# Edge masks kept in memory between two graph stages, and turned masks made by comparison

**Trace summary.** How to read it: one execution, slowest core, us unless ns; L and a number is a source line. 1 busy time by engine, 2 the same in 40 slices (tenths; PEclk the granted TensorE clock), 3 DMA queues, 4 the chain that set the end, 5 groups by cost and what they waited for, 6 DMA issues and landing times. The chain is left out here.

```text
span 4163.0 us, 59961 instructions
## 1 busy us (share of the span) xinstructions
PE 3220.3 (77%) x18623; PEld 2776.9 (67%) x18623; DVE 2484.4 (60%) x6587; ACT 1763.6 (42%) x4710; POOL 2298.2 (55%) x2269
## 2 busy tenths in 40 slices
PE   0269978989889768999568457878778887887887
PEld 0147767878777667888467446666666676666775
DVE  6445445666656552000474367777777777777775
ACT  0035534434444232333123255555555555555553
POOL 2167777777777402222450276666666666666660
PEclk9989989999999959999789778787787778778777
DMA  4163344444444315667454433333333333333330
GB/s 138 43 188 100 107 119 131 128 125 129 128 130 133 82 62 189 235 232 228 124 164 131 138 98 94 94 94 94 95 94 95 95 92 92 94 94 93 93 88 12
DMA packets 320772, 488.35 MB, mean 117 GB/s; under 512 B 55600, under 2 KB 242187, under 8 KB 320459
## 3 DMA queue, kind: packets, MB, share of 16 engines
q0 software_dynamic: 94752, 264.28, 22.8%
q1 hardware_dynamic: 225707, 220.27, 16.6%
HBM read 398.73 MB, written 85.63 MB: 116 GB/s over the span
## 5 line engine op out<-in xcount | busy, mean ns | idle before, releaser
L1831 POOL DMA_INDIRECT e_messages<-att_table,e_src x882 | 1044.7, 1184 | 293.0 <-issue 292.7
L764 POOL DMA_INDIRECT b_messages<-sup_table,e_src x882 | 888.9, 1008 | 275.2 <-issue 268.4
L965 PE MATMUL b_agg<-b_messages,b_spread 128*128 128x256 f32 x1764 | 432.4, 395 | 82.6 <-DMA b_messages<-sup_table,e_src 82.5
L965 PEld LDWEIGHTS b_agg<-b_messages,b_spread 128*128 128x128 f32 x1764 | 335.4, 198 | 134.2 <-issue 88.0
L2230 PE MATMUL e_aggps<-e_messages,e_spread 128*128 128x260 f32 x1764 | 403.2, 388 | 0.0
L2230 PEld LDWEIGHTS e_aggps<-e_messages,e_spread 128*128 128x128 f32 x1764 | 334.4, 192 | 50.0
L1333 POOL DMA_INDIRECT d_rows<-xe_table,slot_token x112 | 105.8, 945 | 409.1 <-PE d_turn L1373 259.3
L775 ACT ACTIVATE b_spread<-b_mask,e_weight 128x128 f32<-128x128 bf16 x882 | 267.4, 392 | 124.4 <-PE b_agg L965 122.6
L1362 DVE TENSOR_TENSOR d_y<-d_down,d_w 128x512 f32<-128x512 f32 x56 | 38.8, 692 | 387.0 <-PE d_down L1394 387.0
L2061 DVE TENSOR_TENSOR e_messages<-e_messages 128x2304 f32<-128x2304 f32 x98 | 247.8, 2567 | 0.0
L1394 PE MATMUL d_down<-d_w,d_hidden 128*128 128x256 f32 x896 | 202.5, 379 | 0.0
(11 more groups left out here) (442 smaller groups left out, 7475.2 us busy)
## 6 DMA issues: line engine op xcount, KB each, us to landing
d_w<-L_ffn_down SPq DMA_DIRECT2D x56, 640.0 KB, 5.0
d_w<-L_ffn_up SPq DMA_DIRECT2D x56, 514.0 KB, 3.9
conv<-c_conv SPq DMA_DIRECT2D x49, 384.0 KB, 2.9
e_conv<-conv SPq DMA_DIRECT2D x49, 384.0 KB, 3.6
y_table<-d_y SPq DMA_DIRECT2D x56, 256.0 KB, 2.1
b_messages<-sup_table,e_src POOLq DMA_INDIRECT x882, 2.8
e_messages<-att_table,e_src POOLq DMA_INDIRECT x882
att_table<-c_table SPq DMA_DIRECT2D x49, 134.0 KB, 2.0
```

Source lines behind the costliest of these rows:

```text
L764: pool.indirect_dma_start(messages[:, q % MSG, j, :], None, g.sup_table[:, :], bass.IndirectOffsetOnAxis(ap=g.e_src[:, e:e + 1], axis=0)). ...
L965: last = pe.matmul(agg_ps[t % 2][:, 0:D], spread[:, q % SPR, c % HALF, :], messages[:, q % MSG, c % HALF, :], start=j == 0, stop=j == STEP ...
L1831: pool.indirect_dma_start(messages[:, t % 3, j, :], None, g.att_table[:, :], bass.IndirectOffsetOnAxis(ap=g.e_src[:, t * STEPS + j:t * STE ...
```

**Starting point.**

- median of 3 runs: 4163.47 us (4163.21 to 4165.58)
- the profiled execution: 4164.72 us, span 4163.0 us
- busy share of the span: PE 77%, PE weight loads 67%, VectorE 60%, GpSimd 55%, ScalarE 42%
- 2700 to 3600 us, in the last stage: busy: PE 724.38, VectorE 697.82, GpSimd 591.06, ScalarE 499.03 us
- the same stretch: granted clock, DMA: 0.80 of full speed, busy share 0.34, 94 GB/s
- 350 to 950 us, in the first graph stage: busy: PE 534.42, GpSimd 462.45, VectorE 333.48, ScalarE 267.86 us
- the same stretch: granted clock, DMA: 0.95 of full speed, busy share 0.42, 121 GB/s

**Reference program.**

```python
def _L0_gnn_ref(input_feature, edge_src, edge_dst, edge_weight, weight, bias):
    support = input_feature @ weight
    msgs = support[edge_src] * edge_weight[:, None]
    output = jax.ops.segment_sum(msgs, edge_dst, num_segments=N_NODES)
    return output + bias

def _L1_gnn_ref(x, edge_index, W, att_src, att_dst, bias):
    ...
    xp = (x @ W).reshape(n, H, C)
    a_src = jnp.einsum('nhc,hc->nh', xp, att_src)
    a_dst = jnp.einsum('nhc,hc->nh', xp, att_dst)
    alpha = jax.nn.leaky_relu(a_src[src] + a_dst[dst], negative_slope=0.2)
    amax = jax.ops.segment_max(alpha, dst, num_segments=n)
    ...
    ex = jnp.exp(alpha - amax[dst])
    denom = jax.ops.segment_sum(ex, dst, num_segments=n)
    w = ex / denom[dst]
    msg = xp[src] * w[..., None]
    agg = jax.ops.segment_sum(msg, dst, num_segments=n)
    ...

x = x + _L0_gnn_ref(xn, ...) + _L0_mix_ref(...)
x = x + _L0_ffn_ref(...)
xn = _layernorm(x)
x = x + _L1_gnn_ref(xn, ...) + _L1_mix_ref(...)
x = x + _L1_ffn_ref(...)
```

**Change tried.** The first graph stage makes its masks in float32 instead of bfloat16 and stores each of them to memory, 98 stores of 590 KB; a mask buffer is written again only when its store is done. The stage of the second layer's projections turns the table of the edges' target positions once and stores it as one bfloat16 row of 2,304 numbers a tile. The last stage loads the float32 masks of a tile into one of three buffers and that row, broadcast to all partitions, into one of two. The sums read the loaded masks. The pick reads the upper half of each float32 number as bfloat16. The turned masks come from one comparison on VectorE of the broadcast row with each partition's number. The comparison, the cast, the 18 transposes and the three copies of the last stage are gone.

```diff
-DVE_ORDER = ("build@0 exponents@1 finish@2 scan@0 norm@3 ...
+DVE_ORDER = ("build@0 exponents@1 finish@2 turn_masks@0 scan@0 norm@3 ...
-ACT_ORDER = ("expand@1 rows@0 exps@1 st0@0 elu@2 xf_turned@3 st1@0 scale@0 square4@1 tanh@2 layer_1@3 st2@0 gates@3 ...
+ACT_ORDER = ("rows@0 exps@1 elu@2 xf_turned@3 scale@0 square4@1 tanh@2 layer_1@3 gates@3 ...
-PE_ORDER = ("scores@0 residual@1 turn_run@0 st0@0 turned@3 st1@0 layer_1@3 st2@0 pick@0 ...
+PE_ORDER = ("scores@0 residual@1 turn_run@0 turned@3 layer_1@3 pick@0 ...
...
 # first graph stage
-        mask = sb("b_mask", [P, MSK, HALF, P], BF16)
+        mask = sb("b_mask", [P, MSK, HALF, P])
...
+            def store_mask(q):
+                sp.wait_ge(s["mask_ready"], q + 1)
+                sp.dma_start(g.masks[q // 2, :, q % 2 * HALF * P:(q % 2 + 1) * HALF * P], mask[:, q % MSK, :, :].rearrange("p j n -> p (j n)")).then_inc(mask_out[q % MSK], 16)
...
                 if q >= MSK:
                     dve.wait_ge(s["spread_ready"], q - MSK + 1)
+                    dve.wait_ge(mask_out[q % MSK], 16 * (q // MSK))
...
 # projections of the second layer
+            sp.dma_start(g.rel.rearrange("(m k) (j n) -> (k j) m n", k=GROUP, n=P), rel[:, :, :]).then_inc(s["rel_out"], 16)
...
+            act.copy(rel[:, :, :], rel_ps[0:GW, 0:GROUP * P].rearrange("p (m n) -> p m n", m=GROUP)).then_inc(s["rel_ready"], 1)
...
+            for m in range(GROUP):
+                last = pe.transpose(rel_ps[0:GW, m * P:(m + 1) * P], dst_h[:, m * GW:(m + 1) * GW], ident_h[:, :])
...
 # last stage
+            def masks(t):
+                if t >= 3:
+                    sp.wait_ge(s["agg_done"], t - 2)
+                sp.dma_start(spread[:, t % 3, :, :].rearrange("p j n -> p (j n)"), g.masks[t, :, :]).then_inc(masks_in[t % 3], 16)
+
+            def nodes_of_edges(t):
+                if t >= 2:
+                    sp.wait_ge(s["spreadt_ready"], t - 1)
+                sp.dma_start(rel[:, t % 2, :], row(g.rel[t, :])).then_inc(rel_in[t % 2], 16)
...
-            def expand(t):
-                act.wait_ge(s["agg_done"], t)
-                act.wait_ge(s["spread_ready"], t + 1)
-                act.copy(spread[:, :, :], spread_h[:, t % 2, :, :]).then_inc(s["expanded"], 1)
...
             def build(t):
-                if t >= 2:
-                    dve.wait_ge(s["expanded"], t - 1)
-                dve.tensor_tensor(spread_h[:, t % 2, :, :], g.node[:, :].unsqueeze(1).broadcast_to([P, STEPS, P]), wide(edges(g.e_dst, t), P), ALU.is_equal).then_inc(s["spread_ready"], 1)
                 dve.tensor_copy(first[:, :, :], wide(edges(g.e_first, t), 4))
...
+            def turn_masks(t):
+                dve.wait_ge(s["fetched_done"], t)
+                dve.wait_ge(rel_in[t % 2], uses(t, 2))
+                dve.tensor_scalar(spread_t[:, :, :].rearrange("p j n -> p (j n)"), rel[:, t % 2, :], mine[:, 0:1], None, ALU.is_equal).then_inc(s["spreadt_ready"], 1)
...
             def pick(t):
-                pe.wait_ge(s["spread_ready"], t + 1)
+                pe.wait_ge(masks_in[t % 3], uses(t, 3))
                 pe.wait_ge(s["runh_ready"], t + 1)
                 for j in range(STEPS):
-                    last = pe.matmul(row_ps[:, j * 13:(j + 1) * 13], spread_h[:, t % 2, j, :], run_h[:, j, :], start=True, stop=True)
+                    upper = spread[:, t % 3, j, :].bitcast(BF16).rearrange("p (n two) -> p n two", two=2)[:, :, 1]
+                    last = pe.matmul(row_ps[:, j * 13:(j + 1) * 13], upper, run_h[:, j, :], start=True, stop=True)
```

More of the change, by code:

```diff
@@ L59 @@
 EARLY = 5
-DVE_ORDER = ("build@0 exponents@1 finish@2 scan@0 norm@3 tangent@1 scale@1 last_of_run@0 gate_1@3 sum_up@2 gate_2@3 "
+DVE_ORDER = ("build@0 exponents@1 finish@2 turn_masks@0 scan@0 norm@3 tangent@1 scale@1 last_of_run@0 gate_1@3 sum_up@2 gate_2@3 "
              "node_max@0 gate_3@3 weigh@3 attend@0 outputs@3")
-ACT_ORDER = ("expand@1 rows@0 exps@1 st0@0 elu@2 xf_turned@3 st1@0 scale@0 square4@1 tanh@2 layer_1@3 st2@0 gates@3 picks@0 relu@-1 "
+ACT_ORDER = ("rows@0 exps@1 elu@2 xf_turned@3 scale@0 square4@1 tanh@2 layer_1@3 gates@3 picks@0 relu@-1 "
              "ratios@3 layer_2@3 fetches@0 weights@3 hx_turned@3 square3@0 copies0@-1 mixed_turned@0 copies1@-1 square2@-1")
-PE_ORDER = ("scores@0 residual@1 turn_run@0 st0@0 turned@3 st1@0 layer_1@3 st2@0 pick@0 sums@1 layer_2@3 "
+PE_ORDER = ("scores@0 residual@1 turn_run@0 turned@3 layer_1@3 pick@0 sums@1 layer_2@3 "
             "lift0@-1 fetch@0 turn_weighed@3 outputs@3 turn_mixed@0 lift1@-1")
@@ L672, in layer0_graph_and_attention @@
         x_loaded = [sem("b_x_in" + str(b)) for b in range(3)]
+        mask_out = [sem("b_mask_out" + str(b)) for b in range(MSK)]
         xn_loaded, base_out, base_loaded = ([sem("b_" + n + str(b)) for b in range(2)] for n in ("xn_in", "base_out", "base_in"))
@@ L734, in load_base @@
                 sp.dma_start(base_in[:, i % 2, :], g.x_plus[at(i), :]).then_inc(base_loaded[i % 2], 16)
+            def store_mask(q):
+                sp.wait_ge(s["mask_ready"], q + 1)
+                sp.dma_start(g.masks[q // 2, :, q % 2 * HALF * P:(q % 2 + 1) * HALF * P], mask[:, q % MSK, :, :].rearrange("p j n -> p (j n)")).then_inc(mask_out[q % MSK], 16)
             for t in range(3):
                 load_x(t)
+            stored = 0
             for kind, i, begin, end in schedule():
@@ L744, in _ @@
                         load_xn(i + 1)
+                while stored < GROUPS and HALF * stored - BUILD_LEAD < max(end, 1):
+                    store_mask(stored)
+                    stored += 1
                 for t in tiles_done(begin, end):
@@ L749, in _ @@
                         load_x(t + 3)
+            for b in range(MSK):
+                sp.wait_ge(mask_out[b], 16 * sum(q % MSK == b for q in range(GROUPS)))
         @block.gpsimd
@@ L1425, in layer1_projections @@
         conv = sb("c_conv", [P, 2, 6, LOT, P])
+        GW = GROUP * STEPS
+        dst_h, ident_h, rel = sb("c_dsth", [P, T * STEPS], BF16), sb("c_identh", [P, P], BF16), sb("c_rel", [GW, GROUP, P], BF16)
+        rel_ps = ctx.enter_context(nc.psum_tensor("c_relps", [P, 1024], BF16))
         turned_ps = bank("c_turn")
@@ L1428, in layer1_projections @@
         names = ("weights valid_made clipped_ready logs_ready pair_ready turned_done pairt_ready projected table_made "
-                 "table_ready conv_ready stats_taken added x2_out").split()
+                 "table_ready conv_ready stats_taken added x2_out dsth_ready rel_turned rel_ready rel_out").split()
         s = {n: sem("c_" + n) for n in names}
@@ L1454, in step @@
                 sp.dma_start(g.conv[t:t + 1, :, :].rearrange("a (c p) n -> p (a c) n", p=P), conv[:, t // LOT % 2, :, t % LOT, :]).then_inc(conv_out[t // LOT % 2], 16)
+            sp.wait_ge(s["rel_ready"], 1)
+            sp.dma_start(g.rel.rearrange("(m k) (j n) -> (k j) m n", k=GROUP, n=P), rel[:, :, :]).then_inc(s["rel_out"], 16)
             for t in range(T):
                 step(t, t % 2)
+            sp.wait_ge(s["rel_out"], 16)
             sp.wait_ge(s["x2_out"], 16 * T)
@@ L1476, in _ @@
         def _(act):
+            act.wait_ge(s["rel_turned"], 1)
+            act.copy(rel[:, :, :], rel_ps[0:GW, 0:GROUP * P].rearrange("p (m n) -> p m n", m=GROUP)).then_inc(s["rel_ready"], 1)
             def logs(n):
@@ L1511, in _ @@
         def _(dve):
+            dve.tensor_copy(ident_h[:, :], g.ident[:, :])
+            dve.tensor_copy(dst_h[:, :], g.e_dst[:, :]).then_inc(s["dsth_ready"], 1)
             def norms(n):
@@ L1667, in step @@
                 last.then_inc(s["projected"], 1)
+            pe.wait_ge(s["dsth_ready"], 1)
+            for m in range(GROUP):
+                last = pe.transpose(rel_ps[0:GW, m * P:(m + 1) * P], dst_h[:, m * GW:(m + 1) * GW], ident_h[:, :])
+            last.then_inc(s["rel_turned"], 1)
             turn(0, 0)
@@ L1696, in layer1_outputs @@
         own = sb("e_own", [P, 4, TBL])
-        spread, spread_h, spread_t = sb("e_spread", [P, STEPS, P]), sb("e_spreadh", [P, 2, STEPS, P], BF16), sb("e_spreadt", [P, STEPS, P], BF16)
-        ident_h = sb("e_identh", [P, P], BF16)
+        spread, spread_t = sb("e_spread", [P, 3, STEPS, P]), sb("e_spreadt", [P, STEPS, P], BF16)
+        rel, mine = sb("e_rel", [P, 2, CAP], BF16), sb("e_mine", [P, 1])
         score, first = sb("e_score", [P, 2, STEPS, 4]), sb("e_first4", [P, STEPS, 4])
@@ L1740, in layer1_outputs @@
         x_rows = sb("e_xrows", [P, 4, D])
-        st_ps = bank("e_st", BF16)
         row_ps, fetch_ps, agg_ps, m_ps, f_ps = bank("e_rowps"), bank("e_fetchps"), bank("e_aggps"), [bank("e_m0"), bank("e_m1")], [bank("e_f0"), bank("e_f1")]
-        names = ("weights identh spread_ready expanded scores_ready turned_rows rows_ready "
-                 "run_ready run_turned st_done st_copied runh_ready picked_done picked_ready nodeh_ready fetched_done fetched_ready "
+        names = ("weights made spreadt_ready scores_ready turned_rows rows_ready "
```

(28 more changed lines are left out.)

**Outcome.** About level: a run takes 0.2% less time than it did.

The changed kernel takes 4156.57 us (18 runs, 4148.87 to 4159.99) beside 4164.06 us for the kernel before (18 runs, 4157.23 to 4168.85): a ratio of 0.998, with a 95% interval of 0.9973 to 0.9987. That is 7.5 us less, where 2.09 us of ScalarE's cast, 1.74 us of VectorE's comparison, 18 transposes and three copies a tile are gone. The profiled execution has a span of 4157.0 us (4163.0 before).

What follows compares the result with a forecast made beforehand. The prediction took a ring of waits across the engines, about 35 us a tile, to pace the last stage. It summed 4163 - 10 (transposes) + 17 (pick) + 3 (stores and row table) = 4173 us, range 4105 to 4210.

Steps and rivals of the forecast that it cites:

- its sign: Whole kernel: 4173 us against 4163, so slower; chances 0.43 slower, 0.25 within 0.2%, 0.32 faster.
- the removed work lay beside the ring: Last stage: removed mask build (2.55 us) and cast (2.09 us) lie off the ring of waits, becoming longer wait before the norm.
- The strongest case for the other side: Last stage: cast and scan, not roots, hold the ring in most tiles; 2 us a tile, 98 us go, giving 4065 us.
- the price of the pick: Last stage, TensorE: strided mask loads cost up to 190 ns instead of 96; 0.35 us a tile, 17 us added.
- the forecast of slower as the likeliest case: Whole kernel: chance 0.43 that the change makes it slower, against 0.32 faster and 0.25 within 0.2%.
- The gain of the steady state: Last stage: the last six removed transposes keep the pick waiting in some tiles; 0.2 us a tile, 10 us in 49 tiles.
- the stores and the row table: First graph stage: mask stores go beside the gathers that set the pace; 3 us added for them and the row table.

**Why the prediction failed on its sign, and what held.**

**The main cause of the small effect, 7.5 us, as predicted: the removed work lay beside the ring that sets the pace.** A tile of the last stage is paced by a ring: VectorE's attention product, a lift on TensorE, ScalarE's squares, GpSimd's roots, VectorE's norm and scaling, the pick and the sums on TensorE, and round again. The norm starts 5.33 us after the squares begin with the change and started 5.42 us after them without it; VectorE's wait for the roots grew from 1.13 to 3.04 us. Three runs show it. With the old comparison (2.56 us) and the old cast (2.10 us) put back beside the change, the kernel took 4162.45 us, 5.9 more, not 100. With GpSimd's roots cut by 1.2 us it took 4096.31 us, 60.3 less. The same cut in the kernel before brought 19.4 us: there the norm also came 1.2 us earlier, but the pick came 8.94 us after it instead of 7.98, held by a second path through ScalarE's cast, the scan and ScalarE's copies. So the removed work had little room beside the ring. With the roots cut in both kernels, the same change is worth 47.1 us.

**The strongest case for the other side,** that the cast and the scan hold the ring in most tiles and 98 us go, is refuted by the same runs. It was close: the path through the cast was only 0.23 us a tile shorter than the ring (35.01 us with the roots cut, 35.24 without).

**The step that failed is the price of the pick.** The prediction added 17 us because the pick's operand became every second half-word, with the 190 ns of a float32 load as the bound. The loads take 98 ns, dense ones took 96, and a whole pick 0.60 us in both kernels: the term is zero, and with it the forecast of slower as the likeliest case falls. Without it the sum would have been 4156 us, beside 4156.57 measured; that is luck, as the gain was put 6 us too small and a cost of 7 us was left out. The row of the float32 loads, which read the same tile, was no guide; the two bfloat16 rows agree to 2 ns. The Trainium skill, "TensorE: Matmul & The Clock Gate", section "Weight-path perf modes — Fast Weight Load (FWL) and DoubleRow", states that the fast load is on for 128 weights that are not float32 and reads its chunks "packed or strided". The trace agrees, with 98 ns strided beside 190 ns for float32.

**The gain of the steady state was undersized and only half understood.** The prediction took 10 us, from the last six of a tile's 18 transposes, ahead of the pick. The 48 tiles between first and last norm got 16.1 us shorter (1656.8 to 1640.7). Without the change the pick starts 8.54 us after the norm in 15 of 42 tiles, the late ones, and 7.67 in the others; with it, 8.04 us in 4 of 42. In 14 of the 15 late tiles TensorE's feed-forward layer runs at a granted clock of 0.50, the lower level of 1.2 GHz (over 3.41 us in one of them, where TensorE had stood idle for 2.88 and 0.92 us shortly before). There the layer ends after VectorE has the pick's other operand ready, so every delay ahead of it counts. Of the 0.35 us that a tile gains (35.24 to 34.90, turns 2 to 45), some 0.28 lie between norm and pick and 0.08 between squares and norm, where they went again with cast and comparison put back. The transposes alone, put back, brought back 0.10 us a tile, transposes and copies together no more; cast and comparison 0.15. In the late tiles before, ScalarE's own copy for that layer came 1.41 us after the norm, with any part put back alone 1.0 to 1.2. Without the change ScalarE stood idle for that copy's operand in 5 of 49 tiles, 9.4 us in all; with it in all 49, 161.0 us; with cast and comparison put back in 48, with transposes and copies in 47. So ScalarE is late where the cast and the copies are both there. No run had both with the loaded masks, so how much of the 16.1 us this is worth is argued and not shown.

**A cost that was not in the sum: the start of the last stage, 7.2 us.** The prediction had 3 us for the stores and the row table. The last stage's gathers began 2.0 us later, but with the same code ahead of them they began anywhere from 2347.7 to 2353.2 us, so these runs do not resolve that term. From there to the first norm it took 142.9 us instead of 135.7, and 142.6 to 146.2 in the three runs with removed work put back. There the roots stand right behind GpSimd's gathers, and its pause between two root operations took 5.40 to 6.28 us in three turns instead of 2.40 to 2.74. With the mask loads cut to an eighteenth, the pauses took 2.72 to 4.85 us and the first norm came 138.3 us after the first gather: 4.6 of the 7.2 us. The kernel took 4149.06 us, but some of that may be chance, as 4.5 us of the gain in its profile lie ahead of the last stage, where nothing was changed. The rest of the 7.2 us stays open; the load of the position row was not cut. In the steady state the 146 GB/s (94 before) cost nothing that shows: with small mask loads (113 GB/s) a tile still takes 34.9 us.

**The sum as measured,** from the two profiles: +2.0 to the last stage (not resolved), +7.2 at its start, -16.1 in its tiles, +0.9 at the end, -6.0 us; the medians differ by 7.5 us. The prediction had +10.

**What to carry to other kernels.**

Follow one turn from a wait around to itself, across all engines, before pricing what a change removes: VectorE was rid of 1.74 us a tile, ScalarE of a cast of 2.09 us and three copies of 0.81 us, and 0.34 us came of it. The value of freed time shows when the ring is cut: the same 1.2 us off the roots brought 60 us with the change and 19 us without it. Ask how far the second-longest path stands behind the ring; here it was 0.23 us a tile. Where a change trades compute for loads, look at the start of the stage separately: it lost 7.2 us there, of which 4.6 came back when loads that are free in the steady state were cut.

**What the runs showed of the hardware.**

- A stationary bfloat16 operand of 128 by 128 that is every second half-word of a float32 tile loads in 98 ns, a dense one in 96.
- A comparison of 2,304 elements takes 815 ns with one bfloat16 source and a number per partition, 2551 ns with two broadcast float32 sources. The Trainium skill, "VectorE: DVE Perf Modes", section "What auto-detection actually checks", states that the engine takes its 4x mode where every tensor is 16-bit with a step of one, and a single source and the destination lie in SBUF with even or equal outer dimensions. The trace agrees with a faster mode, at a factor of 3.1; no run separates the type from the number of sources.
- GpSimd's pause between two small dependent operations took 1.63 us after idle time, 2.40 to 2.74 us in the three turns ahead of the stage's first norm, and 5.40 to 6.28 us there with loads of 1152 and 576 KB a tile beside the gathers. With the larger load cut to 64 KB it took 2.72 to 4.85 us.
